# Residual additions moved to VectorE and half the selections to GpSimd in the drain of a graph layer kernel

### What is the reference?

```python
N_NODES, N_EDGES, D, D_EDGE = 100000, 50000, 128, 64      # dst is sorted
z_node = x @ Wn.T
z_edge = edge_attr_64 @ We.T
a_src, a_dst, a_e = Wa[0, :d], Wa[0, d:2 * d], Wa[0, 2 * d:]
z_src = z_node[src]
logits = z_src @ a_src + z_node[dst] @ a_dst + z_edge @ a_e
e = leaky_relu(logits, 0.2)
m = segment_max(e, dst)
ex = exp(e - m[dst])
s = segment_sum(ex, dst)
alpha = ex / where(s[dst] == 0, 1, s[dst])
h = segment_sum(alpha[:, None] * z_src, dst)
out = layernorm(x + h, axis=-1, eps=1e-5)                 # float32, 100000 x 128
```

### What does the change do?

It acts from step 131 on. For the 14 units 116 to 129, those aggregated at steps 132 to 145 (`shared`), TensorE leaves the identity matmul out, ScalarE's copy is dropped, and VectorE adds the PSUM bank to x in SBUF. Of the four selection matrices of such a unit VectorE makes two and GpSimd two. The ring of selection matrices has three places instead of two, for the whole kernel. The last norm blocks have 4, 3, 2 and 2 units instead of 5, 3 and 3. GpSimd norms three tiles of a unit in the first two steps of the drain, then one, and two in units 127 to 129, where it normed three and, in units 125 to 129, two. VectorE norms two tiles of units 127 and 128 and three of unit 129, where it normed two of units 125 to 127 and three of 128 and 129. In the drain ScalarE takes the root of a block ahead of the norms of its step, and VectorE's last four steps of the scales stand later in their step.

```diff
+SR = 3
...
     at = 0
-    for size in [RB] * 20 + [5, 3, 3]:
+    for size in [RB] * 20 + [4, 3, 2, 2]:
         blocks.append(range(at, at + size))
...
     STEPS = NORM[TAIL] + 2
+
+    def shared(u):
+        return u != TAIL and AGG[u] >= NU + 1
+
+    def added(n):
+        return shared(n // UG)
+
+    def copies(n):
+        return len([g for g in range(n) if not added(g)])
+
+    def additions(n):
+        return len([g for g in range(n) if added(g)])
+
+    def pool_selects(u):
+        return UW // 2 if shared(u) else 0
+
     agg_at = {t: u for u, t in AGG.items()}
...
-        select = sb("select", [P, 2, UW, 2 * P])
+        select = sb("select", [P, SR, UW, 2 * P])
...
                 return 1
-            return 0 if NORM[u] < NU else 2 if u in blocks[-1] or u in blocks[-2] else 3
+            if NORM[u] < NU:
+                return 0
+            return 3 if NORM[u] <= NU + 1 else 2 if u in blocks[-1] or u in blocks[-2] else 1
...
                     gather(pool, u, w)
-            for u in range(NU):
-                if p_norms(u):
-                    pool_norm(pool, u)
+            for t in range(NU, STEPS):
+                if t + 1 in agg_at:
+                    pool_select(pool, agg_at[t + 1])
+                if t in norm_at and p_norms(norm_at[t]):
+                    pool_norm(pool, norm_at[t])
+
+        def pool_select(pool, u):
+            k = batch_of[u]
+            for w in range(windows(u) - pool_selects(u), windows(u)):
+                if w == windows(u) - pool_selects(u):
+                    pool.wait_ge(w_ready, k + 1)
+                    pool.wait_ge(y_ps, UG * (u - SR + 1))
+                g, j = UG * u + w // 2, w % 2
+                at = UW * (u - batches[k][0]) + w
+                ins = nc.gpsimd.tensor_scalar(select[:, u % SR, w, :], node_iota[:, 1:2 * P + 1], rel_cols[:, g, j:j + 1],
+                                              w_cols[:, k % 4, at:at + 1], ALU.is_equal, ALU.mult)
+                if w == windows(u) - 1:
+                    ins.then_inc(select_p, 1)
         def pool_norm(pool, u):
             j = block_of[u]
             pool.wait_ge(rstd_ready, j + 1)
-            pool.wait_ge(y_sb, UG * u + groups(u))
+            pool.wait_ge(y_sb, copies(UG * u + groups(u)))
+            at_least(pool, y_added, additions(UG * u + groups(u)))
             last = tiles(u) - v_norms(u)
...
                 v.wait_ge(w_ready, k + 1)
-                at_least(v, y_ps, UG * (u - 1))
+                at_least(v, y_ps, UG * (u - SR + 1))
             g, j = UG * u + w // 2, w % 2
             at = UW * (u - batches[k][0]) + w
-            ins = nc.vector.tensor_scalar(select[:, u % 2, w, :], node_iota[:, 1:2 * P + 1], rel_cols[:, g, j:j + 1],
+            ins = nc.vector.tensor_scalar(select[:, u % SR, w, :], node_iota[:, 1:2 * P + 1], rel_cols[:, g, j:j + 1],
                                           w_cols[:, k % 4, at:at + 1], ALU.is_equal, ALU.mult)
-            if w == windows(u) - 1:
+            if w == windows(u) - pool_selects(u) - 1:
                 ins.then_inc(select_ready, 1)
         def pe_agg(pe, u, i):
             n = UG * u + i
             bank = y_bank[n % 3]
             last_tile = group_tiles(u) - 1
-            at_least(pe, y_sb, n - 2)
+            at_least(pe, y_sb, copies(n - 2))
+            at_least(pe, y_added, additions(n - 2))
             if i == 0:
                 pe.wait_ge(select_ready, u + 1)
-            nc.tensor.matmul(bank[:, 0:group_tiles(u) * D], ident[:, :],
-                             x_tiles(u, GT * i, group_tiles(u)).rearrange("p k d -> p (k d)"), start=True, stop=False)
+            if i == 1 and pool_selects(u):
+                pe.wait_ge(select_p, len([a for a in range(u + 1) if pool_selects(a)]))
+            if not added(n):
+                nc.tensor.matmul(bank[:, 0:group_tiles(u) * D], ident[:, :],
+                                 x_tiles(u, GT * i, group_tiles(u)).rearrange("p k d -> p (k d)"), start=True, stop=False)
             for m, j in ((0, 0), (1, 0), (1, 1), (2, 1)):
                 if m > last_tile:
                     continue
-                last = nc.tensor.matmul(bank[:, m * D:(m + 1) * D], select[:, u % 2, 2 * i + j, (m - j) * P:(m - j + 1) * P],
-                                        zs_ring[:, u % ZR, 2 * i + j, 0:D], start=False, stop=(m == last_tile and j == 1))
+                last = nc.tensor.matmul(bank[:, m * D:(m + 1) * D], select[:, u % SR, 2 * i + j, (m - j) * P:(m - j + 1) * P],
+                                        zs_ring[:, u % ZR, 2 * i + j, 0:D], start=added(n) and (m, j) != (1, 1),
+                                        stop=(m == last_tile and j == 1) or (added(n) and (m, j) != (1, 0)))
             last.then_inc(y_ps, 1)
...
+        def dve_add(v, u, i):
+            n = UG * u + i
+            at = x_tiles(u, GT * i, group_tiles(u)).rearrange("p k d -> p (k d)")
+            v.wait_ge(y_ps, n + 1)
+            nc.vector.tensor_tensor(at, y_bank[n % 3][:, 0:group_tiles(u) * D], at, ALU.add).then_inc(y_added, 1)
+
         def dve_stats(v, u, k):
             j = block_of[u]
             if k % GT == 0:
-                v.wait_ge(y_sb, UG * u + k // GT + 1)
+                n = UG * u + k // GT
+                if added(n):
+                    v.wait_ge(y_added, additions(n + 1))
+                else:
+                    v.wait_ge(y_sb, copies(n + 1))
             ins = nc.vector.bn_stats(bn6[:, j % 2, UT * (u - blocks[j][0]) + k, :], x_tiles(u, k).rearrange("p k d -> p (k d)"))
...
                     act_src(act, t)
+                if t >= NU and t in rstd_from:
+                    act_root(act, rstd_from[t])
                 for k in range(0, min(norms, 2)):
                     act_norm(act, n, k)
                 if 0 <= t - 1 < NU:
                     for i in range(groups(t - 1)):
                         act_zs(act, t - 1, i)
-                if t in rstd_from:
+                if t < NU and t in rstd_from:
                     act_root(act, rstd_from[t])
                 for k in range(2, min(norms, 4)):
                     act_norm(act, n, k)
                 if t - 1 in rows_from:
                     act_exp(act, rows_from[t - 1])
-                if u is not None:
+                if u is not None and not added(UG * u):
                     act_y(act, u, 0)
                 for k in range(4, norms):
                     act_norm(act, n, k)
-                if u is not None and groups(u) > 1:
+                if u is not None and groups(u) > 1 and not added(UG * u + 1):
                     act_y(act, u, 1)
         PLACES = 4 * UT
         ROWS_AT = [20, 21, 22, 27, 28, 29, 30, 31, 38, 39, 49, 50, 51]
         LAST_ROWS_AT = ROWS_AT[:10] + [p + 2 * PLACES for p in ROWS_AT[10:]]
         RSTD_AT = [1, 2, 3, 12, 13, 14, 15]
+        LAST_RSTD_AT = [1, 2, 3, 16, 17, 18, 19]
...
                             dve_rows(v, k, places.index(at + ago * PLACES))
-                if t in rstd_from and at in RSTD_AT:
-                    dve_rstd(v, rstd_from[t], RSTD_AT.index(at))
+                rstd_at = RSTD_AT if t < NU else LAST_RSTD_AT
+                if t in rstd_from and at in rstd_at:
+                    dve_rstd(v, rstd_from[t], rstd_at.index(at))
...
                     if t < NU and k in (2, 4):
                         dve_match(v, t, k // 2 - 1)
                     chains(t, 4 * k + 1)
+                    if sel is not None and shared(sel) and k < windows(sel) - pool_selects(sel):
+                        dve_select(v, sel, k)
+                    if stat is not None and k in (0, GT) and added(UG * stat + k // GT):
+                        dve_add(v, stat, k // GT)
                     if stat is not None and k < tiles(stat):
                         dve_stats(v, stat, k)
                     chains(t, 4 * k + 2)
                     if n is not None and tiles(n) - v_norms(n) <= k < tiles(n):
                         dve_norm(v, n, k)
-                    if sel is not None and 0 <= k - 2 < windows(sel):
+                    if sel is not None and not shared(sel) and 0 <= k - 2 < windows(sel):
                         dve_select(v, sel, k - 2)
                     chains(t, 4 * k + 3)
```

More of the change, by code:

```diff
@@ L341, in gnn_layer @@
         y_sb = sem("y_sb")
+        y_added = sem("y_added")
+        select_p = sem("select_p")
         stats_done = sem("stats_done")
@@ L1063, in act_norm @@
                 act.wait_ge(rstd_ready, j + 1)
-                act.wait_ge(y_sb, UG * u + groups(u))
+                act.wait_ge(y_sb, copies(UG * u + groups(u)))
+                at_least(act, y_added, additions(UG * u + groups(u)))
             at = UT * (u - blocks[j][0]) + k
```

### Where does the old version spend its time?

How to read it: one execution, slowest core, us unless ns; L and a number is a source line. 1 busy time by engine, 2 the same in 40 slices (tenths; PEclk the granted TensorE clock), 3 DMA queues, 4 the chain that set the end, 5 groups by cost and what they waited for, 6 DMA issues and landing times.

```text
span 804.1 us, 18798 instructions
## 1 busy us (share of the span) xinstructions
PE 689.8 (86%) x5460; PEld 600.9 (75%) x5460; DVE 718.3 (89%) x3669; ACT 561.6 (70%) x1453; POOL 576.0 (72%) x622
## 2 busy tenths in 40 slices
PE   5965445899898999999999998999999999989892
PEld 5954434788787788788887887888888888878772
DVE  4579961899998999999999999999999999999884
ACT  2222222347887888888888888889789788887565
POOL 3787777777777777777777777777777777773363
PEclk9998575799999999999999999999999999999997
DMA  7698949734798798888888889788789788763336
GB/s 244 228 293 242 260 83 241 193 80 127 212 250 225 222 239 238 231 237 241 220 245 243 211 239 247 200 236 253 218 232 252 225 227 252 217 191 117 102 119 201
DMA packets 246691, 171.54 MB, mean 213 GB/s; under 512 B 16687, under 2 KB 236204, under 8 KB 246556
## 3 DMA queue, kind: packets, MB, share of 16 engines
q1 hardware_dynamic: 228588, 130.66, 57.1%
q0 software_dynamic: 17424, 35.73, 17.5%
q10 hardware_dynamic: 576, 3.93, 1.5%
HBM read 117.88 MB, written 52.79 MB: 212 GB/s over the span
## 4 chain that ended last, share of the span: by engine, by line
POOL 52%; issue 17%; DVE 13%; PE 11%; DMA 4%; ACT 1%; POOLq 0%; DVEq 0%; ACTq 0%
POOL src_rows L382 49%; PE y_bank L997 5%; PE y_bank L992 4%; DVE select L980 3%; DVE bn L1011 2%; DVE junk L830 2%; DMA src_rows<-in_x,src_cols 2%; POOL x_ring L436 2%; DMA x_ring<-dst_pad,start 1%; DVE match L861 1%; ACT x_ring L1067 1%; PE z_bank L812 1%; POOL x_ring L771 1%; DMA zs_ring<-in_dst 1%; PE row_bank L877 1%
## 5 line engine op out<-in xcount | busy, mean ns | idle before, releaser
L382 POOL DMA_INDIRECT src_rows<-in_x,src_cols x522 | 515.2, 987 | 159.5 <-issue 157.0
L997 PEld LDWEIGHTS y_bank<-zs_ring,select 128*128 128x128 f32 x2086 | 274.1, 192 | 69.1 <-issue 0.5
L1067 ACT ACTIVATE x_ring<-x_ring,shift,rstd 128x128 f32<-128x128 f32 x704 | 305.2, 486 | 0.0
L997 PE MATMUL y_bank<-zs_ring,select 128*128 128x128 f32 x2086 | 274.9, 275 | 0.0
L992 PE MATMUL y_bank<-x_ring,ident 128*128 128x384 f32 x520 | 215.9, 497 | 19.3 <-DVE select L980 19.2
L1011 DVE BATCH_NORM_STATS2 bn<-x_ring 128x6 f32<-128x128 f32 x780 | 219.2, 284 | 4.6 <-ACT x_ring L1004 4.2
L980 DVE TENSOR_SCALAR select<-node_iota,rel_cols,w_cols 128x256 f32<-128x256 f32 x522 | 216.8, 415 | 1.9 <-PE y_bank L997 1.9
L830 DVE CUSTOM_DVE_ANT_0 junk<-x_ring,v_dst_row 128x128 bf16<-128x128 f32 x780 | 215.6, 281 | 2.9 <-issue 2.1
L1004 ACT ACTIVATE x_ring<-y_bank 128x384 f32<-128x384 f32 x260 | 126.6, 487 | 99.5 <-PE y_bank L997 98.7
L812 PE MATMUL z_bank<-wn_v,src_t 128*128 128x129 f32 x1044 | 149.6, 290 | 0.0
L812 PEld LDWEIGHTS z_bank<-wn_v,src_t 128*128 128x128 f32 x1044 | 138.2, 206 | 0.3 <-ACT src_t L804 0.2
(11 more groups left out here) (143 smaller groups left out, 316.5 us busy)
## 6 DMA issues: line engine op xcount, KB each, us to landing
x_ring<-in_x SPq DMA_DIRECT2D x130, 384.0 KB
out<-x_ring SPq DMA_DIRECT2D x130, 384.0 KB, 3.9
rel_bc<-rel_rows SPq DMA_DIRECT2D x130, 128.0 KB
x_ring<-in_edge_attr SPq DMA_DIRECT2D x9, 960.0 KB, 5.8
src_rows<-in_x,src_cols POOLq DMA_INDIRECT x522
x_ring<-in_edge_attr ACTq DMA_DIRECT2D x4, 960.0 KB, 5.0
rows_ring<-window_rows SPq DMA_DIRECT2D x9, 48.4 KB
window_rows<-x_ring SPq DMA_DIRECT2D x2, 195.0 KB, 5.3
```

Source lines behind the costliest of these rows:

```text
L382: pool.indirect_dma_start(out=src_rows[:, u % GR, w, :], out_offset=None, in_=x[:, :], in_offset=bass.IndirectOffsetOnAxis(ap=src_cols[:, ...
L997: last = nc.tensor.matmul(bank[:, m * D:(m + 1) * D], select[:, u % 2, 2 * i + j, (m - j) * P:(m - j + 1) * P], zs_ring[:, u % ZR, 2 * i + ...
L1067: ins = nc.scalar.activation(tile, tile, ACT.Identity, scale=rstd[:, j % 3, at:at + 1], bias=shift[:, j % 3, at:at + 1])
```

### How long did it take before?

| what | before |
|---|---|
| time, median of 3 runs | 807.15 us (806.64 to 808.81) |
| time of the profiled execution | 806.31 us |
| its span in the trace | 804.1 us |
| TensorE, VectorE, ScalarE, GpSimd busy | 86%, 89%, 70%, 72% of the span |
| mean granted clock of TensorE | 0.954 |

### Did it help?

The edit cost 0.83% of the run time.

| | before | after |
|---|---|---|
| time, median of 7 runs | 806.1 us (805.34 to 808.81) | 812.34 us (810.62 to 815.45) |
| ratio to before, 95% interval | | 1.0083 (1.0066 to 1.0100) |
| span of the profiled execution | 804.1 us | 810.9 us |

What follows compares the result with a forecast made beforehand. The prediction took VectorE to replace TensorE as the drain's limit, with ScalarE's norms lengthening the end: 807.15 + 1 (VectorE's path) + 2.5 (the end), about 810.5 us, range 803 to 816 us.

Steps and rivals of the forecast that it cites:

- The limit moves from TensorE to VectorE: In the drain: TensorE, busy 9.53 of 10 us, stops setting the pace; VectorE, busy 8.44, becomes the limit.
- well below 2: TensorE's time for a shared unit in the drain, in us, once the identity matmuls are left out.
- The addition of 0.54 us: VectorE's 128x384 addition from PSUM in the drain, estimated at about 1 ns a column to take 0.54 us.
- A unit of VectorE of 2.9 to 3.1 us: VectorE's drain unit: 2.6 - 0.8 + 1.1 = 2.9 us, or 3.1 if selections had overlapped and additions do not.
- about 1 us later to slightly earlier: VectorE's path over 14 units: gain of 0 to 3 us, against one more chain of scales of some 1.5 us.
- The end worse by 2 to 3 us, by ScalarE's norms behind the last root: After the last root: ScalarE has 21 norms, 8.3 us instead of 3.9, partly hidden; 2 to 3 us counted.
- GpSimd keeps up: In the drain GpSimd makes its two selections of a unit in some 2.1 us and keeps up.
- TensorE's clock, named as a risk: In the drain: the clock, fully granted before, might fall with TensorE's idle time and add more; no size given.

### Why was the prediction right in direction and range, and where its sum was off?

The forecast was 810.5 us from 807.15, 3.4 us more, with a range of 803 to 816; the kernel took 812.34 us against 806.1 in the same runs, 6.2 us more, a ratio of 1.0083 (1.0066 to 1.0100).

**The main cause.** In the drain, the last steps in which nothing more is read, the additions of the residual moved from TensorE to VectorE, and VectorE had no room for them. With the additions undone alone the kernel took 0.9979 of the time before; with the change as it is, 1.0083. By the traces the additions lengthen the drain, from the last split of the scores on, by 8.6 us (67.7 to 76.3), and the second cause, a backlog of ScalarE's norms behind the last root, lengthens the end by 2.6 us (11.5 to 14.0). The rest of the change gives 3.6 us back up to the last root.

**The limit moves from TensorE to VectorE: right, with two slips.** TensorE went from 9.5 to 6.8 busy us of 10, VectorE from 8.4 to 9.7. TensorE fell less than was said, though: at the full clock, between 760 and 770 us, it was busy 6.71 of 10 us, some 2.0 us in a unit of 2.98, where well below 2 was put. And it had not set the pace alone: between 740 and 790 us of the kernel before, its identity matmuls waited 3.8 us for VectorE's selections.

**The addition of 0.54 us: right.** The addition of 128x384 from PSUM had no row in the trace before; the estimate, from two VectorE rows of other widths at about 1 ns a column, met the measured 0.542. The Trainium skill (VectorE: DVE Perf Modes, the TRN2 errata) gives 120 cycles and one per column at 0.96 GHz for a VectorE instruction from PSUM to SBUF, an estimate of 0.525 us; the measured time, of an instruction that reads SBUF as well, lies 3% above it.

**A unit of VectorE of 2.9 to 3.1 us, and with it VectorE's path "about 1 us later to slightly earlier": mis-sized, and the step that failed.** The path measured 5.0 us until the last root (57.3 to 62.3 from the start of the drain). A unit took 2.98 us only where no chain of scales (the short instructions that turn the statistics of a block of units into its scales) fell into it, one with a chain 4.09, and the mean over 13 units was 3.56. The load was read from one window, from 780 to 790 us, where VectorE fills 2.6 of the 3.1 us of a unit. Over all of 740 to 790 us VectorE was busy 43.2 of 50 us and a unit took 3.48, so that it filled 3.0. An estimate from there, with the forecast's own 0.8 less for two selections, 1.1 more for two additions and 1.5 us for one more chain, spread over 14 units, gives 3.4; the 2 us that GpSimd's selections cost VectorE make it 3.5. Nor had the chains been free before: the kernel's waits of TensorE for VectorE's selections, two of them of 0.9 and 1.0 us, came right behind a chain of scales in which VectorE itself had waited 1.0 and 1.1 us for ScalarE's root.

And the sum stopped at the last aggregation, which came 2.8 us later from the start of the drain. VectorE works one unit behind TensorE, and from the last aggregation to the end of the last root it took 5.3 us instead of 3.1. With the additions undone it still took 4.2, so about half of this belongs to the rest of the change; of the wait of the last root behind ScalarE's norms, 0.7 us, 0.5 was there before. The failed sum also hid a gain: without the additions the last aggregation came 4.7 us earlier than before, with TensorE busy 10.0 of 10 us and no longer waiting for VectorE's selections, so that the price of the additions was larger than the net showed.

**The end worse by 2 to 3 us, by ScalarE's norms behind the last root: right.** From the last root to the end it went from 11.5 to 14.0 us, because ScalarE had 21 norms of 0.39 us left where it had ten. With six of them given to GpSimd the stretch fell to 12.2 us; 0.5 us of their 2.3 did not come back, as the last stores began later behind the last norm.

**GpSimd keeps up: right, but its selection was taken too cheap.** It was put at 1.05 us, twice a norm of half the width, and took 1.26. That was still within the unit's time. What was not foreseen is that it holds VectorE up: with GpSimd's selections cut to 2 of 256 columns the drain was 2.4 us shorter, and one of VectorE's scans over 22x128 took 0.41 us instead of 0.60. The Trainium skill (SBUF — State Buffer, Who interferes with whom) says that a VectorE instruction with two inputs in SBUF contends with a GpSimd instruction that reads SBUF, and that one with at most one SBUF input, outside the two-port modes, does not. The traces agree in part: the instruction that makes `z`, with both inputs in SBUF, took 485 ns beside the long selections and 278 ns beside the short ones; the addition, with one input in PSUM, 542 and 543. But two scans with both inputs in SBUF did not grow (413 and 412 ns beside the long selections, 449 and 474 beside the short ones).

**TensorE's clock, named as a risk: it fell, at a cost of some 0.6 us.** TensorE, no longer busy throughout, was granted 0.75 between 770 and 780 us, partly the level of 1.2 GHz, and eight matmuls took 2.01 us there instead of 1.13. Where the kernel with three instead of one GpSimd norms in units 124 to 126 had the full 2.4 GHz in that window, its last root came 61.7 us from the start of the drain, against 62.3. With the change as it is VectorE, which sets the pace, waited for TensorE only once, 0.57 us, behind 24 matmuls of which most ran at the lower clock (0.50 from 746 to 750 us). With both the selections of GpSimd and the additions cut short, the kernel took 0.9917 of the time before although the clock was at 0.83 between 740 and 750 us.

### What carries over to other kernels?

When work moves from the engine that sets the pace to one that is 84% busy, add up all that the second engine does in that stage, the now-and-then chains too, and follow it to its own last instruction, not to that of the old limit. One window is not the stage: here it gave 2.6 us of VectorE's work a unit, and the whole stage 3.0. In this kernel the engine that runs one stage behind turned its backlog into time after the old limit has ended. And look at who still has a list to work off when the last dependency resolves: an order that puts the last root ahead of seven units' norms saves all of them for the end.

### What did the runs show of the hardware?

A selection on GpSimd (compare and multiply, float32, 256 columns) took 1.26 us against 0.41 to 0.45 on VectorE, and 0.39 us with 2 columns, so some 0.4 us of it do not depend on the width; a norm over 128 columns took 0.48. Splitting the selections between the two engines is therefore not even in time. While GpSimd's part ran, some of VectorE's instructions with two SBUF operands grew by 0.2 us (485 against 278 ns), others did not, and additions with one operand in PSUM stayed at 542 ns. TensorE's granted clock differed between runs of nearly the same drain (0.75 and 1.00 in the same window), with 0.6 us between their last roots.
